# Adaptive layer norm, attention and experts on eight cores: the setup's order of loads, casts, gates and zeroing is changed

## The chip, the cores and the metric

The kernel runs on all 8 cores of one Trainium2 chip. Each core computes one of the eight sequences with the same program, on its own data, without talking to the others. The metric is the device time in microseconds of the slowest core. TensorE (PE) multiplies matrices and loads weights beside that (PEld), VectorE (DVE), ScalarE (ACT) and GpSimd (POOL) work element by element, SyncE (SP) issues loads and stores.

## The reference

One transformer block per sequence of 512 tokens with 128 features. A modulation vector of six parts is made from the conditioning `c`; it shifts and scales the two normalisations and gates the two residual branches. The attention has 16 heads of 8 features, with rotary queries and keys and a GELU on queries, keys and latents. The second half routes each token to 8 of 16 experts and adds a shared one.

```python
mod = (silu(c) @ wmod).reshape(8, 6, 1, 128)
sa, ca, ga, sb, cb, gb = (mod[:, i] for i in range(6))
ga = (2 * (ga >= 0) - 1) * maximum(abs(ga), 0.25)      # gb likewise
h = layernorm(x) * (1 + ca) + sa
x = x + ga * attention(h)       # causal, softmax(gelu(rope(q)) . gelu(rope(k)) / sqrt(8)) @ v
h = layernorm(x) * (1 + cb) + sb
x = x + gb * experts(h)         # 8 of 16 by sigmoid scores + bias, plus a shared one
```

## The kernel before

Every engine has a program of its own, in which the instructions run in the written order, and semaphores tie them together. The program has a setup, written out by hand, and a main part whose order per engine comes from `work_orders`, a planner that lists the steps with estimated durations and picks the next one by the time at which it can start and by how much work hangs on it. The main part holds the query and key stacks, scores, softmax and attention of the 16 heads (four groups of four, "quads", in two halves of the tokens), and then the experts.

The setup is what the change touches. SP issues ten loads in a row (L245 to L254): the input `xt`, the modulation `mod_sb` (conditioning column and all six weight blocks, L246), the projection weights `proj_sb` with the float identity `ident` in them, the rotary tables `trig_sb`, and the rest. VectorE zeroes `k_stack` of quad 0 (L519), takes the statistics of x (L537 to L555), normalises into `xn` (L560, four tiles), copies the modulation columns into `mods` (L570, L571) and applies them to the transposed input as `hT` (L575). Then it casts the identity to bf16 and to the matmul's float type (L577, L578), forms the signed gates in four operations (L581 to L588), makes the four rotary products (`rotate`, L593), adds those of the keys (L606), and takes the low parts of queries and keys (`low_part`, L599), which TensorE multiplies beside the high ones.

GpSimd zeroes `sel`, `vpad`, `mcol` and fills `ckv` (L272 to L275), waits for the projection weights and copies six pieces of the identity into `sel` (L283), zeroes `k_stack` of quads 1 and 2 (L286), adds the rotary products of the queries (L290), zeroes quad 3, and later multiplies weights by the gates and splits the experts' weights (L298 to L316). ScalarE makes SiLU of the conditioning (L370), evicts the gates (L377, L378) when `pe_mods` is 2, then the GELUs of queries and keys from `rot` (L382, L383), and the latents' GELU `ckv` (L388). TensorE runs fillers on a zero tile (`keep_warm`, L782) between the four modulation columns (L789), the four transposes (L795), the two gate products (L798), the four projections (L803) and the latents' projection (L804). In the main part VectorE reduces row maxima (L638) and casts them into `mcol` (L651), which TensorE turns for the softmax; GpSimd's long products run beside that.

Of the kernel before, what the change touches and what calls it, by code (L numbers as in the profile page):

```python
# [5 lines left out]
F32 = mybir.dt.float32  # L6
# [10 lines left out]
S, E = 512, 128  # L17
# [51 lines left out]
MOD_COLS = 1 + 6 * E  # L69
PROJ_W, PROJ_KV, PROJ_BQK, PROJ_BKV, PROJ_KBIAS, PROJ_IDENT = 0, 4 * P, 4 * P + DC, 4 * P + DC + 4, 4 * P + DC + 5, 4 * P + DC + 6  # L70
# [5 lines left out]
def adaln_block(nc, x, mod_in, proj_in, trig, wv, late_in, mask, wg, wu, wd, out):  # L76
    with ExitStack() as ctx:
# [86 lines left out]
        b_mod, b_gates, b_hT, b_kv, b_v = banks[:, 7, 0:4], banks[:, 6, 0:2 * E].rearrange("p (m e) -> p m e", m=2), banks[:, 0, :], banks[:, 7, :], banks[:, 6, :]  # L164
# [24 lines left out]
        mod_loaded, x_loaded, proj_loaded, trig_loaded = sem("mod_loaded"), sem("x_loaded"), sem("proj_loaded"), sem("trig_loaded")  # L189
# [54 lines left out]
        def _(sp):  # L244
            sp.dma_start(xt[:, :, :], x.rearrange("(n p) e -> p n e", p=P)).then_inc(x_loaded, 16)  # L245
            sp.dma_start(mod_sb[:, :], mod_in).then_inc(mod_loaded, 16)  # L246
            sp.dma_start(proj_sb[:, :], proj_in).then_inc(proj_loaded, 16)
            sp.dma_start(trig_sb[:, :, :], trig).then_inc(trig_loaded, 16)
            sp.dma_start(mask_sb[:, :].bitcast(U16), mask).then_inc(mask_loaded, 16)
# [6 lines left out]
            sp.wait_ge(pool_zero, 2 + QUADS)  # L256
# [111 lines left out]
        def _(act):  # L368
            act.wait_ge(mod_loaded, 16)
# [4 lines left out]


# [18 lines left out]
            def keys(g):  # L394
# [4 lines left out]
                if g:  # L399
                    act.wait_ge(pool_zero, 3 + g)  # L400
# [115 lines left out]
        def _(dve):  # L516
# [48 lines left out]
            for _ in range(NEWTON):  # L565
                newton(range(NT), *ln1)
# [709 lines left out]
```

## Time and profile before

| | |
|---|---|
| time, median of 3 runs | 126.77 us (126.33 to 126.99) |
| profiled execution, span of its slowest core (core 3) | 125.1 us; its own time is not listed beside it |
| spans of the eight cores | 123.2 to 125.1 us |
| PE busy | 113.9 us (91%) |
| DVE busy | 91.8 us (73%) |
| ACT busy | 81.1 us (65%) |
| POOL busy | 69.5 us (56%) |
| DMA | 6.03 MB, nearly all in the first 20 us |

A span runs from the first to the last instruction of a core. The page has five parts that matter here: the busy time of each engine; the span in 40 slices with the clock that TensorE was granted; the chain of work that ended last, followed back step by step; the groups of instructions with the idle time before them; and the loads with the time from issue to landing. A clock of 1.00 is 2.4 GHz and 0.50 is 1.2 GHz. An engine that waits costs time only where its wait lies on the chain.

### The profile page before, as it was taken

What the parts mean: (1) busy time and instruction counts of PE and PEld (TensorE: products, weight loads), DVE (VectorE), ACT (ScalarE), POOL (GpSimd) and SP (SyncE); (2) the same over time, 40 slices, a digit from 0 to 9 for tenths busy, and PEclk for the clock granted to TensorE, in tenths of its full rate; (3) what the DMA queues carried; (4) which work ended last, traced back from release to release, by engine and by line L of the source; (5) the groups of instructions that cost most, each with busy time, mean ns of one, the idle gap of its engine ahead of it and who ended that gap; (6) DMA issues with size and microseconds to landing.
All of it is one profiled execution on the core that took longest, in us unless ns stands there. A gap on an engine that the chain in (4) does not pass through costs nothing.

```text
span 125.1 us, 2563 instructions; the slowest of 8 cores (123.2 to 125.1 us)
## 1 busy us (share of the span) xinstructions
PE 113.9 (91%) x856; PEld 84.6 (68%) x856; DVE 91.8 (73%) x242; ACT 81.1 (65%) x199; POOL 69.5 (56%) x109
## 2 busy tenths in 40 slices
PE   5969985899859999999999999999999999999970
PEld 2256323463646666677656688899998989999960
DVE  5778985499999866757897785437876897777751
ACT  4052039999957145677664878748659977888860
POOL 8619379997897624305050230804677785556660
PEclk9986999999997799999999999999999999999998
DMA  2999992000340000000000000000000001000001
GB/s 84 161 299 308 317 337 123 0 5 3 74 96 0 0 3 5 0 0 0 0 5 0 0 5 0 3 0 5 0 0 0 3 5 42 0 0 0 5 0 42
DMA packets 2872, 6.03 MB, mean 48 GB/s; under 512 B 395, under 2 KB 2092, under 8 KB 2476
## 3 DMA queue, kind: packets, MB, share of 16 engines
q1 hardware_dynamic: 2860, 5.88, 16.2%
q8 instruction: 7, 0.11, 0.4%
q14 instruction: 5, 0.04, 0.1%
HBM read 5.09 MB, written 0.26 MB: 43 GB/s over the span
## 4 chain that ended last, share of the span: by engine, by line
PE 59%; DVE 13%; POOL 8%; issue 7%; DMA 5%; ACT 4%; SPq 1%; POOLq 1%; DVEq 0%
PE banks L868 10%; PE banks L967 9%; PE banks L882 9%; PE banks L843 8%; DMA proj_sb<-in_proj 5%; PE banks L950 5%; PE banks L952 5%; PE banks L951 5%; DVE mx L638 3%; POOL k_stack L286 3%; DVE k_stack L618 3%; PE banks L845 2%; DVE mcol L651 1%; PE banks L853 1%; ACT q_stack L392 1%
## 5 line engine op out<-in xcount | busy, mean ns | idle before, releaser
L336 POOL TENSOR_TENSOR xt<-xt,qk 128x256 f32<-128x256 f32 x33 | 24.2, 733 | 15.0 <-ACT qk L483 13.1
L638 DVE TENSOR_REDUCE mx<-banks 128x1 f32<-128x512 f32 (+3 forms) x44 | 26.6, 638 | 6.9 <-PE banks L845 6.6
L444 ACT ACTIVATE probs<-banks 128x384 f32<-128x384 f32 (+1 forms) x48 | 23.9, 526 | 11.3 <-PE banks L868 10.7
L323 POOL TENSOR_SCALAR_AFFINE_SELECT probs<-probs 128x256 f32<-128x256 f32 x32 | 12.8, 408 | 29.1 <-ACT probs L444 29.0
L967 PE MATMUL banks<-wd_raw,hid 128*128 128x128 f32 x136 | 20.7, 278 | 0.6 <-DVE hid L731 0.5
L483 ACT ACTIVATE qk<-banks,comb 128x128 f32<-128x128 f32 x62 | 19.3, 368 | 3.0 <-PE banks L967 1.3
L722 DVE SCALAR_TENSOR_TENSOR qk<-qk,banks 128x256 f32<-128x256 f32 x34 | 14.2, 417 | 8.0 <-ACT qk L468 8.0
L868 PE MATMUL banks<-qm_stack,k_stack 128*128 128x256 f32 x96 | 19.2, 301 | 0.2
L843 PE MATMUL banks<-k_stack,q_stack 128*128 128x512 f32 (+1 forms) x44 | 19.3, 468 | 0.0
L967 PEld LDWEIGHTS banks<-wd_raw,hid 128*128 128x128 f32 x136 | 17.8, 190 | 1.2 <-DVE hid L731 0.9
L731 DVE TENSOR_TENSOR hid<-qk,banks 128x256 f32<-128x256 f32 x34 | 14.2, 419 | 3.7 <-PE banks L967 1.3
L468 ACT ACTIVATE qk<-banks 128x256 f32<-128x256 f32 x34 | 13.1, 386 | 4.7 <-PE banks L952 2.6
L868 PEld LDWEIGHTS banks<-qm_stack,k_stack 128*128 128x128 f32 x96 | 14.3, 195 | 2.8 <-issue 1.2
L882 PE MATMUL banks<-probs,vpad 128*32 128x256 f32 (+1 forms) x192 | 12.6, 353 | 0.0
L782 PE MATMUL banks<-probs 128*128 128x512 bf16 x34 | 11.1, 465 | 1.3 <-DVE probs L518 1.3
L950 PE MATMUL banks<-qk_hi,wg_hi 128*128 128x256 f32 x34 | 12.1, 356 | 0.0
L845 PE MATMUL banks<-mask_sb,identb 128*128 128x128 bf16 (+2 forms) x44 | 11.5, 262 | 0.0
L843 PEld LDWEIGHTS banks<-k_stack,q_stack 128*128 128x128 f32 x44 | 8.9, 203 | 3.1 <-DVE mx L638 1.6
L952 PE MATMUL banks<-qk_hi,wu_hi 128*128 128x256 f32 x34 | 9.6, 281 | 0.0
L950 PE MATMUL banks<-qk_hi,wu_hi 128*128 128x256 f32 x34 | 9.5, 280 | 0.0
L951 PE MATMUL banks<-qk_hi,wu_lo 128*128 128x256 f32 x34 | 9.5, 280 | 0.0
L952 PE MATMUL banks<-qk_hi,wg_hi 128*128 128x256 f32 x34 | 9.5, 280 | 0.0
(126 smaller groups left out, 211.0 us busy)
## 6 DMA issues: line engine op xcount, KB each, us to landing
wg_raw<-in_wg SPq DMA_DIRECT2D x1, 1088.0 KB, 11.0
wu_raw<-in_wu SPq DMA_DIRECT2D x1, 1088.0 KB, 13.1
wd_raw<-in_wd SPq DMA_DIRECT2D x1, 1088.0 KB, 15.3
trig_sb<-in_trig SPq DMA_DIRECT2D x1, 512.0 KB, 8.4
k_stack<-trig_sb SPq DMA_DIRECT2D x4, 128.0 KB, 2.5
mod_sb<-in_mod SPq DMA_DIRECT2D x1, 384.5 KB, 5.3
proj_sb<-in_proj SPq DMA_DIRECT2D x1, 339.0 KB, 6.8
xt<-in_x SPq DMA_DIRECT2D x1, 256.0 KB, 3.1
```

Source lines behind the costliest of these rows:

```text
L336: pool.tensor_tensor(y, y, ye[:, n % 2, :], ALU.add).then_inc(pool_sum, 1)
L444: act.activation(dst, unit_tile(u)[:, 0:dst.shape[1]], ACT.Exp, scale=SCALE).then_inc(act_units, 1)
L483: ins = act.activation(ye[:, n % 2, cols], b_y(n)[:, cols], ACT.Copy, scale=comb[:, HN * h + t, e - 1:e])
L638: v.tensor_reduce(dst, tile_.rearrange("p (a c) -> p a c", a=dst.shape[1]), AX.X, ALU.max).then_inc(dve_rows, 1)
L722: v.scalar_tensor_tensor(out=th[:, n % 2, :], in0=th[:, n % 2, :], scalar=1.0, in1=b_gu(n)[:, 0:HT], op0=ALU.add, op1=ALU.mult).then_inc(d ...
L843: mm(dst, q_stack[:, g, m * P:cols], k_stack[:, g, heads[0]:heads[-1] + 1, 0:cols], start=True, stop=False, skip_group_check=True)
L868: last = mm(unit_tile(u)[:, HT * j:HT * (j + 1) - q0], k_stack[:, g, k % LANES, block * P:(block + 1) * P], qm_stack[:, quad(h, g) % 2, q0 ...
L882: last = mm(b_attn(h)[LANE * c:LANE * (c + 1), HT * gp + q0:HT * (gp + 1)], vpad[:, j, LANES * g + c, :], probs[h][:, g % 2, c, P_AT[h][j] ...
L950: mm(dst, hi[:, e, :], h2_hi[:, cols], start=(m == 0), stop=False, skip_group_check=True)
L951: mm(dst, lo[:, e, :], h2_hi[:, cols], start=False, stop=False, skip_group_check=True)
L952: last = mm(dst, hi[:, e, :], h2_lo[:, cols], start=False, stop=True, skip_group_check=True)
L967: last = mm(b_y(n)[:, P * t:P * (t + 1)], hid[:, n % 2, P * t:P * (t + 1)], wd_gb[:, n % NF, :], start=True, stop=True)
```

## The change

The loads are issued as x, projections, tables, and then the second part of the modulation; its first part, with the conditioning and the two blocks of the first normalisation, is issued by ScalarE. ScalarE zeroes `vpad`, and after its two table loads casts both identities. The second normalisation's columns and the gates are computed by TensorE behind the projections, and evicted by ScalarE ahead of its GELUs. VectorE copies the first normalisation's columns ahead of the normalised tiles, and forms the signed gates between its two low parts. GpSimd zeroes quad 1 first and quads 2 and 3 behind its rotary sum. The planner is told of the latents' GELU as a step and of other starting times. The diff, cut to its core:

```diff
             sp.dma_start(xt[:, :, :], x.rearrange("(n p) e -> p n e", p=P)).then_inc(x_loaded, 16)
-            sp.dma_start(mod_sb[:, :], mod_in).then_inc(mod_loaded, 16)
             sp.dma_start(proj_sb[:, :], proj_in).then_inc(proj_loaded, 16)
             sp.dma_start(trig_sb[:, :, :], trig).then_inc(trig_loaded, 16)
+            sp.dma_start(mod_sb[:, MOD_FIRST:MOD_COLS], mod_in[:, MOD_FIRST:MOD_COLS]).then_inc(gate_loaded, 16)
             sp.dma_start(mask_sb[:, :].bitcast(U16), mask).then_inc(mask_loaded, 16)
...
             pool.memset(sel[:, :, :, :].bitcast(F32), 0.0).then_inc(pool_zero, 1)
-            pool.memset(vpad[:, :, :, :], 0.0).then_inc(pool_zero, 1)
-            pool.memset(mcol[:, :, :].bitcast(F32), 0.0).then_inc(pool_zero, 1)
-            pool.memset(ckv[:, :], 1.0).then_inc(pool_ones, 1)
-
-            pool.wait_ge(pool_zero, 3)
+            pool.memset(k_stack[:, 1, :, :].bitcast(F32), 0.0).then_inc(pool_keys, 1)
+
+            pool.wait_ge(pool_zero, 1)
             pool.wait_ge(proj_loaded, 16)
...
-            for g in range(1, QUADS):
-                pool.memset(k_stack[:, g, :, :].bitcast(F32), 0.0).then_inc(pool_zero, 1)
-                if g == 2:
-
-                    pool.wait_ge(dve_rot, 2)
-                    pool.tensor_tensor(rot[:, 0, 0, :], rot[:, 0, 0, :], rot[:, 0, 1, :], ALU.add).then_inc(pool_rotated, 1)
-
+            pool.memset(ckv[:, :], 1.0).then_inc(pool_ones, 1)
+            pool.memset(mcol[:, :, :].bitcast(F32), 0.0).then_inc(pool_zero, 1)
+
+            pool.wait_ge(dve_rot, 2)
+            pool.tensor_tensor(rot[:, 0, 0, :], rot[:, 0, 0, :], rot[:, 0, 1, :], ALU.add).then_inc(pool_rotated, 1)
+            for g in range(2, QUADS):
+                pool.memset(k_stack[:, g, :, :].bitcast(F32), 0.0).then_inc(pool_keys, 1)
+
+            pool.wait_ge(act_zero, 1)
...
+            act.dma_start(mod_sb[:, 0:MOD_FIRST], mod_in[:, 0:MOD_FIRST]).then_inc(mod_loaded, 16)
+            act.memzero(vpad[:, :, :, :].rearrange("p n h w -> p (n h w)")).then_inc(act_zero, 1)
             act.wait_ge(mod_loaded, 16)
             act.activation(cs_cols[:, :], mod_sb[:, MOD_C:MOD_C + 1].broadcast_to([P, P]), ACT.Silu).then_inc(act_cs, 1)
             act.wait_ge(act_cs, 1)
             act.activation(idle[:, :], cs_cols[:, 0:1], ACT.Gelu)
+            act.wait_ge(proj_loaded, 16)
+            act.activation(identr[:, :], ident, ACT.Copy).then_inc(act_const, 1)
+            act.activation(identb[:, :], ident, ACT.Copy).then_inc(act_const, 1)
             act.wait_ge(pe_mods, 2)
+            act.activation(mods[:, 2:3], b_mod2[:, 0:1], ACT.Copy).then_inc(act_gates, 1)
+            act.activation(mods[:, 3:4], b_mod2[:, 1:2], ACT.Copy, bias=1.0).then_inc(act_gates, 1)
             act.activation(gates[:, :, :], b_gates, ACT.Copy).then_inc(act_gates, 1)
...
+            dve.wait_ge(pe_mods, 1)
+            v.tensor_copy(mods[:, 0:1], b_mod[:, 0:1]).then_inc(dve_mods, 1)
+            v.tensor_scalar(mods[:, 1:2], b_mod[:, 1:2], 1.0, None, ALU.add).then_inc(dve_mods, 1)
             normed(xt, range(NT), *ln1)
-            dve.wait_ge(pe_mods, 1)
-            v.tensor_copy(mods[:, 0:4:2], b_mod[:, 0:4:2]).then_inc(dve_mods, 1)
-            v.tensor_scalar(mods[:, 1:4:2], b_mod[:, 1:4:2], 1.0, None, ALU.add).then_inc(dve_mods, 1)
             dve.wait_ge(dve_mods, 2)
-
             dve.wait_ge(pe_hT, 1)
             v.tensor_scalar(hT[:, :], b_hT, mods[:, 1:2], mods[:, 0:1], ALU.mult, ALU.add).then_inc(dve_hT, 1)
-            v.tensor_copy(identb[:, :], ident).then_inc(dve_const, 1)
-            v.tensor_copy(identr[:, :], ident).then_inc(dve_const, 1)
-
-            dve.wait_ge(act_gates, 2)
-            v.tensor_scalar(sign[:, :, :], gates[:, :, :], 0.0, 2.0, ALU.is_ge, ALU.mult).then_inc(dve_gates, 1)
-            v.tensor_scalar(size[:, :, :], size[:, :, :], 0.25, None, ALU.max).then_inc(dve_gates, 1)
-            dve.wait_ge(dve_gates, 2)
-            v.scalar_tensor_tensor(out=gates[:, :, :], in0=sign[:, :, :], scalar=-1.0, in1=size[:, :, :],
-                                   op0=ALU.add, op1=ALU.mult).then_inc(dve_gates, 1)
-
-            dve.wait_ge(dve_gates, 3)
-            v.tensor_scalar(gates[:, 1, :], gates[:, 1, :], 0.5, None, ALU.mult).then_inc(dve_gates, 1)
+            def signed_gates():
+                dve.wait_ge(act_gates, 4)
...
             low_part(0)
+            signed_gates()
             low_part(1)
...
-            keep_warm(13)
+            keep_warm(12)
             pe.wait_ge(act_cs, 1)
-            for k, m in enumerate((0, 1, 3, 4)):
+            for k, m in enumerate((0, 1)):
                 last = mm(b_mod[:, k:k + 1], wmod[:, m, :], cs_cols[:, 0:1], start=True, stop=True)
             last.then_inc(pe_mods, 1)
-            keep_warm(1)
+            keep_warm(4)
             pe.wait_ge(proj_loaded, 16)
             for n in range(NT):
                 pe.wait_ge(dve_ln1, LN1_STEPS - NT + n + 1)
                 last = nc.tensor.transpose(b_hT[:, n * P:(n + 1) * P], xn[:, n, :], ident)
             last.then_inc(pe_hT, 1)
+            keep_warm(2)
+            pe.wait_ge(dve_hT, 1)
+            for k in range(4):
+                mm(b_rot(k), wqkv[:, k, :], hT[:, :], start=True, stop=True).then_inc(pe_proj, 1)
+            pe.wait_ge(dve_mods, 2)
+            mm(b_kv[0:DC, :], proj_sb[:, PROJ_KV:PROJ_BQK], hT[:, :], start=True, stop=True).then_inc(pe_proj, 1)
+            pe.wait_ge(gate_loaded, 16)
+            for k, m in enumerate((3, 4)):
+                mm(b_mod2[:, k:k + 1], wmod[:, m, :], cs_cols[:, 0:1], start=True, stop=True)
             for k, m in enumerate((2, 5)):
                 last = mm(b_gates[:, k, :], cs_cols[:, :], wmod[:, m, :], start=True, stop=True)
             last.then_inc(pe_mods, 1)
-            keep_warm(3)
-            pe.wait_ge(dve_hT, 1)
-            for k in range(4):
-                mm(b_rot(k), wqkv[:, k, :], hT[:, :], start=True, stop=True).then_inc(pe_proj, 1)
-            mm(b_kv[0:DC, :], proj_sb[:, PROJ_KV:PROJ_BQK], hT[:, :], start=True, stop=True).then_inc(pe_proj, 1)
             keep_warm(8)
...
+    ckv = add("act", 660, ("latents",), ("act", ("queries", 0)))
...
-    free = dict(pe=0, act=600, dve=3000, pool=2200, sp=0)
+    free = dict(pe=0, act=1200, dve=1800, pool=4800, sp=0)
```

On ScalarE the rows from the small GELU that loads the table (`idle`) to the first GELU of the queries, before:

```order
L373 ACTIVATE idle<-cs_cols 128x1
L377 ACTIVATE gates<-banks 128x256
L378 ACTIVATE mod_sb<-banks 128x256
L382 ACTIVATE qk<-probs 128x512
L383 ACTIVATE qk_hi<-probs 128x512
L382 ACTIVATE qk<-probs 128x512
```

and now, where the engine's opening (its load, the zeroing of `vpad` and the SiLU with a table load each) stands ahead of these:

```order
L378 ACTIVATE idle<-cs_cols 128x1
L381 ACTIVATE identr<-proj_sb 128x128
L382 ACTIVATE identb<-proj_sb 128x128
L385 ACTIVATE mods<-banks 128x1
L386 ACTIVATE mods<-banks 128x1
L387 ACTIVATE gates<-banks 128x256
L388 ACTIVATE mod_sb<-banks 128x256
L392 ACTIVATE qk<-probs 128x512
L393 ACTIVATE qk_hi<-probs 128x512
```

The two identity casts and the two columns of `mods` come in, and the gates stay ahead of the GELUs.

On TensorE the setup before (`probs` is the fillers' tile, `cs_cols,mod_sb` modulation columns, `proj_sb,xn` transposes, `mod_sb,cs_cols` gate products, `hT,proj_sb` projections):

```order
L782 MATMUL banks<-probs 128x512 x13
L789 MATMUL banks<-cs_cols,mod_sb 128x1 x4
L782 MATMUL banks<-probs 128x512
L795 MATMUL banks<-proj_sb,xn 128x128 x4
L798 MATMUL banks<-mod_sb,cs_cols 128x128 x2
L782 MATMUL banks<-probs 128x512 x3
L803 MATMUL banks<-hT,proj_sb 128x512 x4
L804 MATMUL banks<-hT,proj_sb 32x512
L782 MATMUL banks<-probs 128x512 x8
L809 MATMUL banks<-qk_hi,sel 128x512
```

and now:

```order
L792 MATMUL banks<-probs 128x512 x12
L799 MATMUL banks<-cs_cols,mod_sb 128x1 x2
L792 MATMUL banks<-probs 128x512 x4
L805 MATMUL banks<-proj_sb,xn 128x128 x4
L792 MATMUL banks<-probs 128x512 x2
L810 MATMUL banks<-hT,proj_sb 128x512 x4
L812 MATMUL banks<-hT,proj_sb 32x512
L815 MATMUL banks<-cs_cols,mod_sb 128x1 x2
L817 MATMUL banks<-mod_sb,cs_cols 128x128 x2
L792 MATMUL banks<-probs 128x512 x8
L823 MATMUL banks<-qk_hi,sel 128x512
```

The gate products and two of the four modulation columns stand behind the latents' projection, and the fillers are 12, 4 and 2 where they were 13, 1 and 3.

On VectorE from the normalised tiles to the low parts of the queries, before:

```order
L560 TENSOR_SCALAR xn<-xt,mv,rstd 128x128 x4
L570 COPY mods<-banks 128x2
L571 TENSOR_SCALAR mods<-banks 128x2
L575 TENSOR_SCALAR hT<-banks,mods 128x512
L577 CAST identb<-proj_sb 128x128
L578 CAST identr<-proj_sb 128x128
L581 TENSOR_SCALAR mod_sb<-gates 128x256
L582 TENSOR_SCALAR mod_sb<-mod_sb 128x256
L584 SCALAR_TENSOR_TENSOR gates<-mod_sb 128x256
L588 TENSOR_SCALAR gates<-gates 128x128
L593 SCALAR_TENSOR_TENSOR probs<-banks,proj_sb,trig_sb 128x512 x4
L606 TENSOR_TENSOR probs<-probs 128x512
```

and now:

```order
L580 COPY mods<-banks 128x1
L581 TENSOR_SCALAR mods<-banks 128x1
L572 TENSOR_SCALAR xn<-xt,mv,rstd 128x128 x4
L586 TENSOR_SCALAR hT<-banks,mods 128x512
L602 SCALAR_TENSOR_TENSOR probs<-banks,proj_sb,trig_sb 128x512 x4
L615 TENSOR_TENSOR probs<-probs 128x512
L608 TENSOR_TENSOR qk_lo<-qk,qk_hi 128x512
L590 TENSOR_SCALAR mod_sb<-gates 128x256
L591 TENSOR_SCALAR mod_sb<-mod_sb 128x256
L593 SCALAR_TENSOR_TENSOR gates<-mod_sb 128x256
L597 TENSOR_SCALAR gates<-gates 128x128
L608 TENSOR_TENSOR qk_lo<-qk,qk_hi 128x512
```

The casts are gone, the copies of `mods` stand ahead of the tiles, and the four gate operations stand behind the first low part.

## Rows read from the trace of the kernel before

**Rows 1.** Spans of the cores: core, span, mean granted clock of TensorE.

```profile
core 3: 125.1 us, clock 0.970
```

**Rows 2.** Chain that ended last, core 3: start us, us, what.

```profile
1.83 6.83 DMA proj_sb<-in_proj
...
10.26 3.45 POOL k_stack L286 x2
13.74 2.64 issue
...
17.71 0.63 ACT qk L382
...
22.89 0.50 PE banks L809
```

**Rows 3.** Timeline of VectorE, core 3: start us, us, line, operation, out<-in, count.

```profile
3.90 0.87 DVE L537 BATCH_NORM_STATS2 stats<-xt 128x6 f32<-128x128 f32 x4 [0.56 <-DMA xt<-in_x]
...
7.41 1.11 DVE L560 TENSOR_SCALAR xn<-xt,mv,rstd 128x128 f32<-128x128 f32 x4
8.44 0.15 DVE L570 COPY mods<-banks 128x2 f32<-128x2 f32 x1
...
9.93 0.81 DVE L575 TENSOR_SCALAR hT<-banks,mods 128x512 f32<-128x512 f32 x1 [1.28 <-PE banks L795]
...
10.66 3.17 DVE L577 CAST identb<-proj_sb 128x128 bf16<-128x128 f32 x1
...
13.81 0.27 DVE L581 TENSOR_SCALAR mod_sb<-gates 128x256 f32<-128x256 f32 x1
...
14.93 2.72 DVE L593 SCALAR_TENSOR_TENSOR probs<-banks,proj_sb,trig_sb 128x512 f32<-128x512 f32 x4
```

**Rows 4.** Timeline of TensorE on core 0, 7.5 to 15.5 us.

```profile
7.51 1.05 PE L789 MATMUL banks<-cs_cols,mod_sb 128*128 128x1 f32 x8 [0.52 <-ACT cs_cols L370]
...
9.26 0.66 PE L795 MATMUL banks<-proj_sb,xn 128*128 128x128 f32 x4 [0.47 <-DMA proj_sb<-in_proj]
9.76 0.61 PE L798 MATMUL banks<-mod_sb,cs_cols 128*128 128x128 f32 x4
...
10.90 3.70 PE L803 MATMUL banks<-hT,proj_sb 128*128 128x512 f32 x8
...
15.51 1.90 PE L782 MATMUL banks<-probs 128*128 128x512 bf16 x8
```

**Rows 5.** Groups of ScalarE by form: busy us, mean ns, idle before.

```profile
L435 ACT ACTIVATE wg_hi<-wg_raw 128x768 fp32r<-128x768 f32 x2 | 1.7, 845 | 0.0
...
L373 ACT ACT_TABLE_LOAD x1 | 1.3, 1283 | 0.0
```

**Rows 6.** Timeline of ScalarE, core 3, 10.7 to 11.4 us.

```profile
10.71 0.38 ACT L377 ACTIVATE gates<-banks 128x256 f32<-128x256 f32 x1 [2.31 <-PE banks L798]
10.99 0.38 ACT L378 ACTIVATE mod_sb<-banks 128x256 f32<-128x256 f32 x1
```

**Rows 7.** Loads: queue, count, KB, us from issue to landing.

```profile
mod_sb<-in_mod SPq DMA_DIRECT2D x1, 384.5 KB, 5.3
...
xt<-in_x SPq DMA_DIRECT2D x1, 256.0 KB, 3.1
```

**Rows 8.** Stretches, core 3: busy per engine, then granted clock, DMA share, GB/s.

```profile
3.00:3.50 0.50, 0.50 (x3) 0.22 (x2) 0.34 (x1) 0.00 (x0) 0.50 (x1) 1.00 1.68 280
...
9.00:10.00 1.00, 1.00 (x6) 1.00 (x5) 0.07 (x1) 0.00 (x0) 1.00 (x6) 0.50 1.02 287
...
40.00:42.00 2.00, 2.00 (x9) 1.39 (x8) 1.97 (x4) 0.49 (x1) 1.40 (x3) 0.50 0.00 0
```

**Rows 9.** The `mcol` cast: all eight (ns min/median/max), then two of the timeline.

```profile
L651 DVE CAST mcol<-mx x8: 165/174/1005, 29.4 to 71.3; 128x8 fp32r<-128x8 f32 x8
...
32.74 0.64 DVE L651 CAST mcol<-mx 128x8 fp32r<-128x8 f32 x1
...
35.55 1.00 DVE L651 CAST mcol<-mx 128x8 fp32r<-128x8 f32 x1
```

More of the change, by code:

```diff
@@ L254, in _ @@
             sp.dma_start(wd_raw[:, :, :], wd).then_inc(wd_loaded, 16)
-            sp.wait_ge(pool_zero, 2 + QUADS)
+            sp.wait_ge(pool_keys, QUADS - 1)
+            sp.wait_ge(dve_zero, 1)
             sp.wait_ge(act_units, unit_no["keys", QUADS - 1] + 1)
@@ L383, in _, with latents @@
                 act.activation(qk_hi[:, t, :], rot[:, t, 0, :], ACT.Gelu).then_inc(act_hi, 1)
-                if t == 1:
-                    act.wait_ge(pe_proj, 5)
-                    act.wait_ge(pool_ones, 1)
-                    act.activation(ckv[0:DC, :], b_kv[0:DC, :], ACT.Gelu, bias=proj_sb[0:DC, PROJ_BKV:PROJ_BKV + 1]).then_inc(act_ckv, 1)
+            def latents():
+                act.wait_ge(pe_proj, 5)
+                act.wait_ge(pool_ones, 1)
+                act.activation(ckv[0:DC, :], b_kv[0:DC, :], ACT.Gelu, bias=proj_sb[0:DC, PROJ_BKV:PROJ_BKV + 1]).then_inc(act_ckv, 1)
             def queries(g):
@@ L399, in keys @@
                 if g:
-                    act.wait_ge(pool_zero, 3 + g)
+                    act.wait_ge(pool_keys, g)
                 for c in ACT_LANES:
@@ L488, in _ @@
                     queries(step[1])
+                elif step[0] == "latents":
+                    latents()
                 elif step[0] == "keys":
@@ L575, in _ @@
             v.tensor_scalar(hT[:, :], b_hT, mods[:, 1:2], mods[:, 0:1], ALU.mult, ALU.add).then_inc(dve_hT, 1)
-            v.tensor_copy(identb[:, :], ident).then_inc(dve_const, 1)
-            v.tensor_copy(identr[:, :], ident).then_inc(dve_const, 1)
-            dve.wait_ge(act_gates, 2)
-            v.tensor_scalar(sign[:, :, :], gates[:, :, :], 0.0, 2.0, ALU.is_ge, ALU.mult).then_inc(dve_gates, 1)
-            v.tensor_scalar(size[:, :, :], size[:, :, :], 0.25, None, ALU.max).then_inc(dve_gates, 1)
-            dve.wait_ge(dve_gates, 2)
-            v.scalar_tensor_tensor(out=gates[:, :, :], in0=sign[:, :, :], scalar=-1.0, in1=size[:, :, :],
-                                   op0=ALU.add, op1=ALU.mult).then_inc(dve_gates, 1)
-            dve.wait_ge(dve_gates, 3)
-            v.tensor_scalar(gates[:, 1, :], gates[:, 1, :], 0.5, None, ALU.mult).then_inc(dve_gates, 1)
+            def signed_gates():
+                dve.wait_ge(act_gates, 4)
+                v.tensor_scalar(sign[:, :, :], gates[:, :, :], 0.0, 2.0, ALU.is_ge, ALU.mult).then_inc(dve_gates, 1)
+                v.tensor_scalar(size[:, :, :], size[:, :, :], 0.25, None, ALU.max).then_inc(dve_gates, 1)
+                dve.wait_ge(dve_gates, 2)
+                v.scalar_tensor_tensor(out=gates[:, :, :], in0=sign[:, :, :], scalar=-1.0, in1=size[:, :, :],
+                                       op0=ALU.add, op1=ALU.mult).then_inc(dve_gates, 1)
+                dve.wait_ge(dve_gates, 3)
+                v.tensor_scalar(gates[:, 1, :], gates[:, 1, :], 0.5, None, ALU.mult).then_inc(dve_gates, 1)
             def rotate(k):
@@ L645, in split_max @@
                 if q == 0:
-                    dve.wait_ge(pool_zero, 3)
+                    dve.wait_ge(pool_zero, 2)
                 else:
@@ L1090, in work_orders @@
     flat = add("sp", 5000, ("keys",), act_k)
-    pe_v = add("pe", 872, ("values",), ("pe", ("keys", 0)))
+    ckv = add("act", 660, ("latents",), ("act", ("queries", 0)))
+    pe_v = add("pe", 872, ("values",), ("pe", ("keys", 0)), ckv)
     dve_v = add("dve", 660, ("values",), pe_v)
```

16 lines of the change are left out of this document (9 added, 7 removed).

## Prediction

> **What bounds the kernel now.** I read the spans of the cores first, then the chain that ended last, and followed its first 18 us on each engine. The slowest core is core 3, at 125.1 us of span [rows 1]. Its chain begins with the landing of the projection weights at 8.66 us (1.83 + 6.83), goes over GpSimd's zeroing of `k_stack` and a gap called "issue" of 2.64 us, and comes to ScalarE's first GELU of the queries at 17.71 us [rows 2]. What hides in the memsets and the gap is seen on VectorE [rows 3]: `hT` is done at 10.74 us (9.93 + 0.81), and then the identity cast lasts until 13.83 us, just behind the end of GpSimd's second memset (10.26 + 3.45 = 13.71). Four gate operations fill 13.81 to 14.93, and four rotations follow (2.72 us). They could have followed the projections: on core 0 these start at 10.90 and last 3.70 us [rows 4]. So the casts cost the chain some two microseconds. From 37 us on TensorE is nearly always busy, and what comes sooner at the first GELU can come sooner at the end.
>
> **The casts leave VectorE.** Both go to ScalarE, which has nothing to do there: ahead of the gates at 10.71 it waits 2.31 us [rows 6]. An eviction of 256 columns lasts 0.38 us there, so two casts of 128 columns cost at most 0.76, all in that gap. The memsets of `k_stack` 2 and 3 go behind the rotary sum. VectorE then rotates as soon as the projections arrive: with the last one at about 14, the last rotation (0.68, a quarter of 2.72) ends near 14.7. GpSimd's part of the rotary sum needs only the first two and is done by about 14.2. By this part alone the first GELU would start at 14.3.
>
> **The gates take its place.** This is the step that decides. ScalarE waits for `pe_mods` at 2 before it evicts the gates, and its GELUs stand behind these in its program. TensorE now gives that second count only after the four projections, the latents' projection, two columns of modulation and the two gate products. So the new path is: x, normalisation, `hT`, all of TensorE's block, the gates on ScalarE, GELU. Worked out from x:
>
> - x lands at 3.9 (0.8 + 3.1) [rows 3, 7]. The first third of the modulation is now issued on ScalarE's queue at the same time. x and the modulation, 256 KB and 384.5 KB one behind the other, landed at 3.9 and 6.6 (1.3 + 5.3) [rows 7], so 384.5 KB took 2.7 us. Another 128.5 KB ahead of x's last bytes costs 0.9 by that, and nothing where it goes behind x. The rate in the half microsecond while they ran was 280 GB/s [rows 8], by which it is 0.46. I take 0.3, between that row and nothing: x at 4.2.
> - From the first statistic to the first normalised tile 3.51 (7.41 less 3.90). The two small copies now stand ahead of the tiles: 0.2 (0.15 for one, overlapped; bounds 0.15 and 0.3). The tiles take 1.11 [rows 3]. That gives 9.0.
> - The last transpose with its waits 0.4 (four in a row last 0.66 [rows 4]), then `hT` 0.81 and 0.05 to TensorE: 10.3.
> - From the first projection to the filler behind the latents' projection 4.6 (15.51 less 10.90). Two one-column products 0.5 (four took 1.05), two gate products 0.6 [rows 4]: 16.0.
> - On ScalarE two one-column evictions at 0.1 to 0.15 from start to start, and two of 0.38 that overlap by 0.1 [rows 6]: 0.85. GELU at 16.85 against 17.71. **The gain is 0.86 us.**
>
> What else must be on time. The projection weights have 256 KB less ahead of them, so at the 2.7 us for 384.5 KB they land 1.8 sooner at best, at about 7; the tiles are ready later than that. ScalarE's opening holds a DMA issue (0.4), a table load (1.28), a zeroing of 2048 columns (768 columns take 0.845, so at most 2.25 by proportion), another table load (1.28) and the SiLU (0.3) [rows 5]: from 0.8 that is 6.4, and the two products end at 7.0. VectorE wants them at 7.7, so the cover is 0.7 us; beyond it each microsecond falls on the path. The rest of the modulation has the same bytes ahead as the tables had, and is wanted only at about 15. On VectorE the gate operations (1.1 us) now stand between the two low parts. The first low part can run at 18.1, the second is done by 20.7; the first key matmul stood at 22.89 [rows 2] and moves to 22.0, so that costs nothing. GpSimd's product with the gates moves by tenths, with no reader near.
>
> In the query and key stage the latents' GELU goes behind two query evictions and one weight split goes later. That frees ScalarE by up to one split (0.845) ahead of the keys, but VectorE's keys wait for TensorE there, so I take nothing. Up to 37 us VectorE binds and takes the shift as it is. **Sum:** −0.86. The profiled execution has only its span, 125.1 us; 126.77 is the median of the runs, 1.7 us more, which I take as what lies around a span. Forecast: 126.77 − 0.86 = 125.9 us.
>
> **The port.** VectorE's small `mcol` cast lasts 0.17 us at its fastest and typically, and 0.64 and 1.00 us at 32.74 and 35.55, beside GpSimd's long products [rows 9]. The Trainium skill, "SBUF — State Buffer", § SBUF: two separate sides, calls the port pair that GpSimd and a two-port VectorE operation share an exclusive lock, held for a whole instruction; the trace agrees, by the identity cast of 3.17 us above all. As the change moves VectorE's casts by most of a microsecond against GpSimd's queue, these waits are drawn anew. They cost 0.47 + 0.83 = 1.30 now. The bounds are nothing and, for two, one memset's length each (3.45 for two, so 3.4). I keep 1.3 as the value between, and both ends as rivals.
>
> Against the early load there is a rule too: the Trainium skill, "DMA: Bandwidth & Descriptors", § Issuing engines are not separate DMA queues, says that transfers issued by different engines run on the same 16 engines and interleave. By that x pays for all of the modulation's first part, and the sum would be −0.7 instead of −0.86; no row of before has a load on ScalarE's queue.
>
> **Rivals.**
> - *TensorE at half clock in the projections.* Core 3 had a granted clock of 0.50, that is 1.2 GHz, at 9 to 10 us and again at 40 to 42 [rows 8]. On core 0 the transposes lasted 0.66 us in all, at the full clock [rows 4]. Before, transposes and fillers fell into the slow stretch; from 10.3 on it would be projections. Each microsecond of it costs half a microsecond: 0.5 to 1. That leaves 0 to −0.3, about 126.6 us. For it: the clock now falls just there. Against: the gap ahead of the modulation is shorter, and four fillers stand behind it where one stood.
> - *One cast waits in full*: 1.7 for 0.47, so −0.86 + 1.2, about 127.1.
> - *Both casts wait in full*, and the change ends slower: 3.4 for 1.30 is +2.1, less 0.86: +1.2, 128.0 us. It decides, past 0.5%, once the two waits reach 2.8 us together. That GpSimd has long products there speaks for it; that both casts must come just behind a product's start speaks against.
> - *Neither waits*: −0.86 − 1.30, 124.6 us. GpSimd's order changes, one gated product goes behind the masks.
> - *The gates don't hold the GELUs*, the change doing all that its first part promises: GELU at 14.3, −3.4, 123.4. The order of ScalarE's program speaks against it.
>
> **How the numbers follow.** Forecast 0.50; half clock 0.18; one full wait 0.10; both 0.08; neither 0.12; gates no bound 0.02. A measurement of this kernel can tell about 0.5%, 0.63 us. Faster (below 126.14): 0.12 + 0.02 + 0.41 of the forecast's 0.50, whose own range is 125.3 to 126.4: 0.55. Slower (above 127.40): 0.08, and 0.05 for half clock and a full wait together: 0.13. Same: 0.32. The range reaches from 124.6 to 127.2: it leaves out both full waits, their slow neighbour, and the far end of the fast cases.
>
> **What the profile after would show.** First GELU of the queries on ScalarE at 16.3 to 17.3, right behind its own gates, with GpSimd's sum done by 14.5; the rotations spread out behind the projections; no cast of 128 columns over 0.5 us; projections from about 10.3; x at 3.9 to 4.4. If GELU comes sooner and the end doesn't, the two `mcol` casts between 31 and 36 us or the clock between 36 and 43 us have it. The prediction is wrong if the statistics start after 4.8, if the SiLU starts after 7, or if the projections run at 1.2 GHz.

## The result and the profile after

| | before | after |
|---|---|---|
| time, median of 4 runs each | 126.57 us (126.33 to 126.99) | 128.89 us (128.16 to 129.52) |
| ratio after / before | | 1.0159 (95% interval 1.0113 to 1.0205) |
| span of the slowest core | 125.1 us (core 3) | 127.7 us (core 5) |
| first GELU of the queries on the eight cores, median | 17.8 us (17.42 to 18.28) | 19.4 us (17.19 to 19.81) |
| from that GELU to the end of the span, median | 106.5 us (105.75 to 107.39) | 106.5 us (106.41 to 107.89) |

The change makes the kernel 1.1 to 2.1% slower; the forecast of 125.9 us, its range and its sign missed. The last two rows say where: the GELUs start 1.6 us later in the median, and nearly all else is as long as it was. On the slowest core, which sets the time, the GELU is 2.1 us later (19.81 for 17.71) and what follows 0.5 longer (107.9 for 107.4). In some executions groups of cores run at a clock of 0.83 throughout (in all of those with the first part on SP's queue, with 12 and 4 fillers, and of the two under "Together"), and in five of the ten with the zeroings moved and the products paced single cores at 0.92 to 0.94 (129.47 to 133.21 us); all these are left out, and an experiment that is then without a timed run is judged by the median span of its remaining cores.

The spans of the best and the worst core:

```profile
core 2: 123.6 us, clock 0.999
...
core 5: 127.7 us, clock 0.973
```

The chain that ended last, core 5 (start, us, what):

```profile
0.81 4.60 DMA xt<-in_x
5.43 0.88 DVE stats L549 x4
...
11.67 5.40 PE banks L810 x8
...
19.96 0.51 ACT qk L392
...
34.68 1.79 DVE mcol L661
```

It begins with x now, where [rows 2] began with the projection weights, and the projections and one small cast stand in it.

The loads, core 5 (queue, count, KB, us from issue to landing), which answer to [rows 7]:

```profile
xt<-in_x SPq DMA_DIRECT2D x1, 256.0 KB, 4.6
...
mod_sb<-in_mod ACTq DMA_DIRECT2D x1, 128.5 KB, 4.0
```

Both are issued at 0.8. x needs 4.6 us where it needed 3.1. On the eight cores the statistics start at 4.43 to 5.61, before at 3.72 to 4.20.

The timeline of core 5, to be read beside [rows 3, 4, 6]:

```profile
5.43 0.87 DVE L549 BATCH_NORM_STATS2 stats<-xt 128x6 f32<-128x128 f32 x4 [2.09 <-DMA xt<-in_x]
5.78 0.31 ACT L375 ACTIVATE cs_cols<-mod_sb 128x128 f32<-128x128 f32 x1
...
7.71 0.29 ACT L382 ACTIVATE identb<-proj_sb 128x128 bf16<-128x128 f32 x1
...
9.18 1.12 DVE L572 TENSOR_SCALAR xn<-xt,mv,rstd 128x128 f32<-128x128 f32 x4
...
9.87 0.81 PE L805 MATMUL banks<-proj_sb,xn 128*128 128x128 f32 x4 [2.24 <-DVE xn L572]
...
11.67 5.40 PE L810 MATMUL banks<-hT,proj_sb 128*128 128x512 f32 x8 [0.55 <-DVE hT L586]
...
15.78 1.26 POOL L290 TENSOR_TENSOR probs<-probs 128x512 f32<-128x512 f32 x1 [6.13 <-DVE probs L602]
...
18.44 0.69 PE L817 MATMUL banks<-mod_sb,cs_cols 128*128 128x128 f32 x4
...
19.17 0.17 ACT L385 ACTIVATE mods<-banks 128x1 f32<-128x1 f32 x1 [11.16 <-PE banks L817]
...
19.81 0.65 ACT L392 ACTIVATE qk<-probs 128x512 f32<-128x512 f32 x1
```

The identity casts last 0.29 us each on ScalarE. GpSimd's half of the rotary sum ends at 17.04 (15.78 + 1.26), and the GELU waits until 19.81 behind ScalarE's own evictions. TensorE had idled for 2.24 us ahead of the transposes, and the projections last 5.40. The granted clock is half in nearly all of them, as in the third row (40 to 42 us):

```profile
12.00:14.00 2.00, 2.00 (x4) 0.77 (x3) 0.67 (x1) 0.00 (x0) 0.00 (x0) 0.56 0.93 275
14.00:16.00 2.00, 2.00 (x4) 0.77 (x3) 0.83 (x2) 0.00 (x0) 0.22 (x1) 0.58 0.93 357
...
40.00:42.00 2.00, 2.00 (x9) 1.36 (x9) 1.93 (x5) 0.39 (x1) 1.91 (x2) 0.50 0.02 4
```

Six cores have projections of 4.82 to 5.40 us; cores 1 and 2 have them at full clock. Core 2 (123.6 us) shows the same program with both troubles small:

```profile
4.43 0.87 DVE L549 BATCH_NORM_STATS2 stats<-xt 128x6 f32<-128x128 f32 x4 [1.09 <-DMA xt<-in_x]
...
8.95 0.81 PE L805 MATMUL banks<-proj_sb,xn 128*128 128x128 f32 x4 [0.77 <-DVE xn L572]
...
10.74 3.70 PE L810 MATMUL banks<-hT,proj_sb 128*128 128x512 f32 x8 [0.55 <-DVE hT L586]
...
17.19 0.65 ACT L392 ACTIVATE qk<-probs 128x512 f32<-128x512 f32 x1
```

Last, the small casts on core 5 beside GpSimd's products, which answer to [rows 9]:

```profile
31.30 0.17 DVE L661 CAST mcol<-mx 128x8 fp32r<-128x8 f32 x1
...
34.60 1.83 POOL L313 TENSOR_TENSOR wg_lo<-wg_raw,wg_hi 128x768 fp32r<-128x768 f32 x1 [0.78 <-ACT wg_hi L445]
...
34.68 1.78 DVE L661 CAST mcol<-mx 128x8 fp32r<-128x8 f32 x1
...
38.77 0.21 DVE L661 CAST mcol<-mx 128x8 fp32r<-128x8 f32 x1
```

On every core the second cast lasts 1.74 to 1.78 us and ends 0.02 to 0.04 us behind the product that began just ahead of it. But the third, 1.00 before, is short. Core 2, whose clock stays full there in both kernels, takes 10.04 us from the first cast to the fourth (28.67 to 38.71) and took 10.13 before (29.11 to 39.24). This stretch is as slow as it was, in another form.

### The profile page after: what moved, and what is told of

Same layout as the page of the kernel before. It is cut to its first block, busy times and chain, and to the rows that moved or that the text cites. A ratio compares the mean times of both kernels' runs of the same rounds, so it can differ in the third digit from the quotient of the medians.

```text
span 127.7 us, 2573 instructions; the slowest of 8 cores (123.6 to 127.7 us)
## 1 busy us (share of the span) xinstructions
PE 115.6 (91%) x859; PEld 84.4 (66%) x859; DVE 89.4 (70%) x240; ACT 84.8 (66%) x205; POOL 67.9 (53%) x108
## 4 chain that ended last, share of the span: by engine, by line
PE 64%; DVE 17%; issue 5%; ACT 4%; DMA 4%; POOL 3%; POOLq 1%; DVEq 0%
PE banks L882 9%; PE banks L981 9%; PE banks L896 9%; PE banks L857 7%; PE banks L964 5%; PE banks L966 5%; PE banks L965 5%; PE banks L810 4%; DMA xt<-in_x 4%; DVE mx L648 3%; DVE k_stack L628 3%; PE banks L859 2%; DVE mcol L661 2%; PE banks L867 1%; ACT q_stack L402 1%
## 5 line engine op out<-in xcount | busy, mean ns | idle before, releaser
L493 ACT ACTIVATE qk<-banks,comb 128x128 f32<-128x128 f32 x62 | 19.4, 369 | 3.0 <-PE banks L981 1.3
L857 PE MATMUL banks<-k_stack,q_stack 128*128 128x512 f32 (+1 forms) x44 | 18.6, 452 | 0.1
L981 PEld LDWEIGHTS banks<-wd_raw,hid 128*128 128x128 f32 x136 | 17.8, 190 | 1.2 <-DVE hid L741 0.9
L792 PE MATMUL banks<-probs 128*128 128x512 bf16 x37 | 12.1, 467 | 1.3 <-DVE probs L530 1.3
```

The lines of the kernel that those rows point to most:

```text
L493: ins = act.activation(ye[:, n % 2, cols], b_y(n)[:, cols], ACT.Copy, scale=comb[:, HN * h + t, e - 1:e])
L857: mm(dst, q_stack[:, g, m * P:cols], k_stack[:, g, heads[0]:heads[-1] + 1, 0:cols], start=True, stop=False, skip_group_check=True)
L981: last = mm(b_y(n)[:, P * t:P * (t + 1)], hid[:, n % 2, P * t:P * (t + 1)], wd_gb[:, n % NF, :], start=True, stop=True)
```

## The experiments

"The changed kernel" and "the kernel before" name what each starts from. Over all runs the median span of a core is 125.85 us for the changed kernel and 124.0 for the one before.

**The load beside x.** Taken off ScalarE's queue in the changed kernel, and issued by SP between x and the projection weights:

```diff
             sp.dma_start(xt[:, :, :], x.rearrange("(n p) e -> p n e", p=P)).then_inc(x_loaded, 16)
+            sp.dma_start(mod_sb[:, 0:MOD_FIRST], mod_in[:, 0:MOD_FIRST]).then_inc(mod_loaded, 16)
...
-            act.dma_start(mod_sb[:, 0:MOD_FIRST], mod_in[:, 0:MOD_FIRST]).then_inc(mod_loaded, 16)
```

> The changed kernel, but the first part of the modulation is issued by SyncE between x and the projection weights and not by ScalarE. Theory A (the load on ScalarE's queue takes engine time from x): x lands at 3.8 to 4.2 us again instead of 4.4 to 5.6, every core's statistics start about 1.2 us sooner, the gap of TensorE ahead of the transposes shrinks by as much, and the time falls by 1.2 to 2.5 us, to 126.4 to 127.7. Theory B (x is late because the projection weights now follow it): x stays at 4.4 to 5.6 and the time at 128.9. The weights should land some 0.3 us later than in the changed kernel by either.

The statistics start at 3.62 to 4.09 on four cores and at 4.82 to 4.97 on the other four. Over all traces they start at 4.35 to 6.01 where the block is issued beside x (48 cores, median 5.0), at 3.62 to 5.02 where it is issued right behind it (24 cores, median 4.1), and at 3.62 to 4.32 with the loads in the former order (24 cores, median 3.9). So in the median the load beside x costs it 0.9 us. The median core is at 124.75 us, 1.1 under the changed kernel's. Core 0, the earliest:

```profile
3.62 0.87 DVE L549 BATCH_NORM_STATS2 stats<-xt 128x6 f32<-128x128 f32 x4 [0.28 <-DMA xt<-in_x]
...
9.61 3.70 PE L810 MATMUL banks<-hT,proj_sb 128*128 128x512 f32 x8 [0.55 <-DVE hT L586]
```

Its first GELU is at 16.06 and its span 122.5. With the same load one place further back (behind the projection weights):

> The changed kernel with no load on ScalarE's queue: SyncE issues x, the projection weights, the first part of the modulation, the tables. Theory A (a load issued beside x delays it): x lands at 3.7 to 4.2 on all cores. Theory B (the projection weights right behind x delay it): 4.4 to 5.6 on all or most, as in the changed kernel. SiLU waits for its part until about 7.5 us by either, so the columns and the tiles behind them can be later than x alone makes them.

x came at 3.74 to 4.85, but the SiLU only at 6.91 to 8.47, and the median core stands at 125.45: what x wins, the conditioning loses.

The other way round, the kernel before with its whole modulation load on ScalarE's queue:

```diff
-            sp.dma_start(mod_sb[:, :], mod_in).then_inc(mod_loaded, 16)
...
+            act.dma_start(mod_sb[:, :], mod_in).then_inc(mod_loaded, 16)
             act.wait_ge(mod_loaded, 16)
```

> The kernel before, with its whole modulation load (384.5 KB) issued by ScalarE at the same time as x by SyncE, so that projection weights follow x on SyncE's queue. Theory A (what is issued beside x takes from x): x lands at 4.4 to 5.6 us instead of 3.7 to 4.2. Theory B (x is late when the projection weights follow it on its own queue): the same, so the run below is to be read with it. If x stays at 3.7 to 4.2, neither holds.

```profile
mod_sb<-in_mod ACTq DMA_DIRECT2D x1, 384.5 KB, 7.0
...
xt<-in_x SPq DMA_DIRECT2D x1, 256.0 KB, 7.7
```

The statistics start at 6.48 to 9.02 us, far beyond the 4.4 to 5.6 expected, the spans are 127.1 to 131.0, and its one run took 133.03 us. The fair comparison for this run is the one above, with the projection weights behind x too and nothing beside it: there the statistics start at 4.4 in the median, here at 8.3. So 384.5 KB beside x cost it 3.9 us, where the forecast had 2.7 for them. From the first GELU to the end this kernel takes 105.8 to 107.4 us, as the kernel before does: what the start loses comes out whole at the end.

**The clock in the projections.** The changed kernel with more fillers:

```diff
-            keep_warm(4)
+            keep_warm(12)
...
-            keep_warm(2)
+            keep_warm(4)
```

> The changed kernel with 12 fillers instead of 4 between the modulation columns and the transposes and 4 instead of 2 behind the transposes, so that TensorE does not stand idle before the projections. Theory A (the slower part of the loss is the clock, which falls because TensorE waits there for the late x): the granted clock stays at 1.00 from 11 to 16 us on all or nearly all cores, eight projection passes last 3.7 us instead of 4.8 to 5.4, and the time falls by about 1.5 us, to 127.4. Rival (the clock falls there whatever TensorE does ahead): the projections last 5.3 us on most cores and the time is 128.9 or a little more.

Timeline of TensorE, core 5, where x is as late as anywhere:

```profile
5.62 0.87 DVE L549 BATCH_NORM_STATS2 stats<-xt 128x6 f32<-128x128 f32 x4 [2.29 <-DMA xt<-in_x]
...
9.94 0.99 PE L805 MATMUL banks<-proj_sb,xn 128*128 128x128 f32 x4 [0.27 <-DVE xn L572]
...
11.91 3.70 PE L810 MATMUL banks<-hT,proj_sb 128*128 128x512 f32 x8
```

All eight cores have projections of 3.70 us with x at 4.36 to 5.62, and the median core is at 124.8 us, 1.05 less. So the half clock is a cost of its own and goes with TensorE's idle time, not with x itself. A smaller dose, 8 and 3 fillers, was to give a time:

> The changed kernel with 8 and 3 filler matmuls where it has 4 and 2, between the statistics and the projections. Theory (the projections run at half clock since TensorE idles up to 2.2 us ahead of them): they take 3.7 us on most cores instead of 4.8 to 5.4, the first GELU comes about 1.2 us earlier on those, and the time is about 127.5. Rival (the clock there costs nothing at the end, or falls later instead): projections 3.7 and the time still 128.5 to 129.2.

Seven of eight cores have 3.70, and the median core is at 124.75. The time stays inconclusive: the only run that counts took 128.46 us, which is nearer to the rival's 128.5 to 129.2 than to the 127.5 of the theory.

**The gates behind the GELUs.** In the changed kernel ScalarE evicts the gates behind its four GELUs, and VectorE signs them behind both low parts (`signed_gates` behind `low_part(1)`, not shown):

```diff
+            for t in range(2):
+                act.wait_ge((pool_rotated, dve_rotated)[t], 1)
+                act.activation(qk[:, t, :], rot[:, t, 0, :], ACT.Gelu).then_inc(act_gelu, 1)
+                act.activation(qk_hi[:, t, :], rot[:, t, 0, :], ACT.Gelu).then_inc(act_hi, 1)
             act.wait_ge(pe_mods, 2)
```

> The changed kernel, with ScalarE's wait for the gate products and its four evictions moved behind its four GELUs, and VectorE's signed gates behind both low parts. Theory A (the gates ahead of the GELUs are on the path): the first GELU starts at the end of GpSimd's rotary sum, 2.0 to 2.7 us sooner on each core than now, the GELU of the keys at the end of VectorE's sum, 1.2 to 1.8 us sooner, and the time falls by 1.3 to 2 us, to 127.0 to 127.6. Rival (the path is set by the late projections, and the next work of ScalarE waits for the keys' sum anyway): the time falls by less than 0.5 us.

127.8 us, a ratio to the kernel before of 1.0055 (1.0017 to 1.0092). The first GELU starts at the end of GpSimd's sum, on core 5 so:

```profile
14.11 1.27 POOL L290 TENSOR_TENSOR probs<-probs 128x512 f32<-128x512 f32 x1 [4.88 <-DVE probs L602]
...
15.41 0.63 ACT L386 ACTIVATE qk<-probs 128x512 f32<-128x512 f32 x1 [7.40 <-POOL probs L290]
```

The gates do hold the GELUs in the changed kernel. But only 1.1 to 1.3 us arrive at the end (by the time and by the ratio), for 2.2 at the median GELU: from the first GELU to the end it is now 107.4 instead of 106.4, of which 1.0 is lost before the first `k_stack` operation (6.77 us behind the GELU instead of 5.78), where the evictions stand now.

**The casts and the zeroing alone.** The kernel before, with GpSimd's three zeroings behind its rotary sum and nothing else:

```diff
+            pool.wait_ge(dve_rot, 2)
+            pool.tensor_tensor(rot[:, 0, 0, :], rot[:, 0, 0, :], rot[:, 0, 1, :], ALU.add).then_inc(pool_rotated, 1)
             for g in range(1, QUADS):
                 pool.memset(k_stack[:, g, :, :].bitcast(F32), 0.0).then_inc(pool_zero, 1)
-                if g == 2:
-
-                    pool.wait_ge(dve_rot, 2)
-                    pool.tensor_tensor(rot[:, 0, 0, :], rot[:, 0, 0, :], rot[:, 0, 1, :], ALU.add).then_inc(pool_rotated, 1)
```

> The kernel before, with one part of the change alone: GpSimd's three memsets of k_stack stand behind its rotary sum. Theory A (VectorE's identity casts waited for GpSimd's memsets): both casts on VectorE last under 0.5 us instead of 2.8 to 3.6, the rotations follow the projections, the first GELU starts at about 16 instead of 17.4 to 18.3, and the time falls by 1.3 us or so, to 125.3. Rival (the casts are slow by themselves, or the wait only moves elsewhere, to the rows of quad 1 that need its memset): the casts last about 3 us still, or the first keys of quad 1 wait, and the time stays within 0.4 us of 126.6.

On core 3 the identity cast falls from 3.17 to 0.22 us without leaving VectorE: it waited for the memsets.

```profile
10.57 0.22 DVE L575 CAST identb<-proj_sb 128x128 bf16<-128x128 f32 x1
```

The first GELU comes at 13.94 to 16.53 instead of 17.42 to 18.28. And the time is about 127.5 us, ratio 1.0034 (0.9986 to 1.0082): none of it is left. Core 3 shows where it went:

```profile
27.45 1.81 POOL L308 TENSOR_TENSOR wu_lo<-wu_raw,wu_hi 128x768 fp32r<-128x768 f32 x1
...
28.09 1.21 DVE L649 CAST mcol<-mx 128x8 fp32r<-128x8 f32 x1
...
29.23 1.80 POOL L314 TENSOR_TENSOR wd_raw<-wd_raw,gates 128x768 f32<-128x768 f32 x1
29.33 1.73 DVE L651 TENSOR_TENSOR mcol<-mx,mcol 128x8 fp32r<-128x8 f32 x1
```

Two instructions of 8 elements per partition last 1.21 and 1.73 us beside two products. From the GELU to the end it is 108.0 to 108.8 us, in the median 2.1 more than before; on four cores the granted clock also falls to 0.50 at 34 to 36 us.

**The products paced.** If a small instruction waits because a product began just ahead of it, the product must begin behind it. GpSimd waits for VectorE's pair of `mcol` instructions ahead of the third, fourth and fifth product of the kernel just shown (a count of 2, 4, 6), and ahead of the fifth and sixth of the changed kernel (4, 6):

```diff
+            products = 0
             for step in orders["pool"]:
...
+                if step[0] in ("low_weights", "gated_weights"):
+                    if products in {4: 4, 5: 6}:
+                        pool.wait_ge(dve_mcol, {4: 4, 5: 6}[products])
+                    products += 1
```

> The kernel before with GpSimd's three zeroings of k_stack behind the rotation, and with GpSimd's third, fourth and fifth product of the weights held until VectorE has finished the pair of mcol instructions that stands before it. Theory (the small mcol instructions on VectorE wait for a whole GpSimd product that has begun just ahead of them): the first pair, 1.21 + 1.73 us without the pacing, falls to 0.2 + 0.2, the last cast from 1.2 to 1.5 to under 0.5, and the kernel gains what the earlier GELUs gave back, some 1.5 us: 125.5 to 126.3, below the kernel before. Rival (the wait only moves: the held products are late for TensorE, or begin beside the next cast): the sum of the mcol instructions stays above 4 us or TensorE waits for a low part, and the time is 127 or more.

> The changed kernel with GpSimd's fifth and sixth product of the weights held until VectorE's second and third pair of mcol instructions are done. Theory (the second mcol cast is long because a GpSimd product begins right ahead of it): it falls from 1.74 to 1.78 us to under 0.3 on all cores and the time falls by 1.0 to 1.5, to 127.4 to 127.9. Rival (the next cast or the next tensor instruction takes the wait over, or the low part comes late): the cast is short, another one long, and the time stays at 128.5 to 129.2.

The changed kernel so paced takes 126.81 us, ratio to the kernel before 0.9991 (0.9951 to 1.0032). That is 2.1 under the changed kernel, by the time and by the ratio, and above the 1.0 to 1.5 expected. Core 5:

```profile
32.93 0.17 DVE L666 CAST mcol<-mx 128x8 fp32r<-128x8 f32 x1
33.13 0.17 DVE L668 TENSOR_TENSOR mcol<-mx,mcol 128x8 fp32r<-128x8 f32 x1
...
33.39 1.83 POOL L313 TENSOR_TENSOR wg_lo<-wg_raw,wg_hi 128x768 fp32r<-128x768 f32 x1 [1.32 <-DVE mcol L668]
```

The product waits 1.32 us, the cast nothing, and no other engine is late for it: from the GELU to the end it is 104.6 to 104.7 us on all eight cores, against 106.4 to 107.9. The first GELU is where it was (17.68 to 20.01). None of the eight has a fall of the clock between 34 and 48 us. The kernel also gives a measure, within one execution, of the clock in the projections:

```profile
core 3: 122.3 us, clock 1.000
core 4: 122.6 us, clock 0.995
...
core 6: 124.4 us, clock 0.986
core 7: 124.2 us, clock 0.985
```

Cores 1, 3, 4 and 5 have projections of 3.70 us and spans of 122.3 to 122.7; cores 0, 2, 6 and 7 have 5.13 to 5.40 and 124.2 to 124.6. x came at 4.73 to 5.39 on the first four and at 4.74 to 5.61 on the others. The means are 1.8 us apart, of which 0.2 stands there when `hT` begins; the half clock costs 1.6.

The kernel with the zeroings moved gained less by its pacing: ratio 0.9983 (0.9937 to 1.0029), where it had 1.0034, some 0.6 us for the 1.5 expected, and the two intervals overlap, so that even this gain is not shown. The instructions of its first three pairs last 0.18 us at most, but the wait shows up later (core 5):

```profile
41.30 1.55 POOL L308 TENSOR_TENSOR wu_lo<-wu_raw,wu_hi 128x640 fp32r<-128x640 f32 x1
...
41.40 1.50 DVE L656 TENSOR_TENSOR mcol<-mx,mcol 128x8 fp32r<-128x8 f32 x1
```

Seven cores end at 121.3 to 123.0 us, and core 6, whose clock falls to 0.50 at 42 us, at 124.4. On cores 4 and 7 the same instruction lasts 2.93 and 2.92 us. The theory holds at the instructions that were paced, the rival at the end.

**Together.** The order on SP's queue and 7 and 4 fillers:

> The changed kernel with two cures at once: the first part of the modulation issued by SyncE right behind x, and 7 and 4 fillers instead of 4 and 2 ahead of the projections. Theory A (a late x and a clock that falls behind it make the whole loss against the forecast): projections at full clock on all cores (3.7 us), first GELU at 16 to 18 us, and about 1.5 to 2 us less than the changed kernel's 128.9, so 127.0 or a little below, level with the kernel before. Rival (the loss also has a third term, a full wait of the second mcol cast, 1.76 us, that stays): no better than 127.0, and the cast at 31 to 35 us still lasts 1.7 us.

All eight cores have 3.70 us. Over its six runs only four cores can be compared: 122.7, 123.4, 123.8 and 127.6 us. On cores 2 and 3 the second cast still lasts 1.76 and 1.77 us, as the rival said. With the gates behind the GELUs as well:

> As the run above, and ScalarE's four evictions of columns and gates behind its GELUs, VectorE's signed gates behind both low parts. Theory A: GELUs start with the rotary sums, 1.3 to 2.4 us sooner than with the gates ahead, and the time falls to 125.0 to 126.0, below the kernel before. Rival (everything that comes sooner at the GELU is given back to waits of VectorE's small casts on GpSimd's products and to a slower clock around 40 us): 126.5 to 127.

GELUs at 13.86 to 16.29, four cores that can be compared at 121.5 to 125.2; on core 2 two casts last 0.96 and 1.22 us. Neither gives a time, and whether the two cures add up is not shown. The version that beats both kernels has the gates behind the GELUs and the pacing:

> The changed kernel with both corrections that single runs bear out: the gates behind the GELUs, which took 1.0 off the changed kernel by itself, and the two GpSimd products paced behind VectorE's mcol pairs, which took 2.1 off. Theory (the two costs lie at different places of one chain and add up): the first GELU comes with GpSimd's sum, the second cast is under 0.3, and the time is about 125.8, clearly under the kernel before it. Rival (the earlier GELUs move VectorE's and GpSimd's work against each other, as they did with the zeroings moved, and another cast or the clock at 38 to 44 us takes the gain): 126.6 to 127.3, no better than with the pacing alone.

125.66 us (7 runs, 125.36 to 126.48), ratio to the kernel before 0.9897 (0.9859 to 0.9934). All second casts last 0.17 or 0.18, and the spans are 120.8 to 123.8 us. The two gains add up (1.1 to 1.3 and 2.1 alone, 3.2 to 3.3 together), though six cores still have projections of 4.31 to 5.77 and x still comes at 4.40 to 5.68.

## Why the prediction was wrong

**Right.** The casts leave VectorE: 0.29 us each, in ScalarE's gap. "The gates take its place": the GELUs start behind the evictions, 2.3 to 2.8 us after GpSimd's sum. ScalarE's opening was on time (SiLU done at 6.09, forecast 6.4), the projection weights came at 6.2 to 7.4 (about 7), the statistics-to-tiles stretch took 3.75 us (3.71), and the evictions 0.64 (0.85). On core 2, where x comes at 4.43 and the clock is full, GELU follows 12.76 us behind x; the sum has 16.85 − 4.2 = 12.65. The chain's links were right, two of its terms were not.

**Failed, first: "I take 0.3 ... x at 4.2".** It came at 4.43 to 5.61. I priced 128.5 KB by a bandwidth, with nothing to 0.9 as the bounds, and took a value near nothing. x is 0.5 to 1.7 us later than the former 3.9, on five cores beyond the upper bound. Over all traces the load beside x costs 0.9 in the median, three times the term of the sum and as much as its upper bound. The Trainium skill, "DMA: Bandwidth & Descriptors", § Issuing engines are not separate DMA queues, says that such transfers interleave on the same engines. That x pays, the runs confirm (0.9 us for the small load, 3.9 for the large one); the −0.7 worked out from it was still far too mild.

**Failed, second: "from the first projection to the filler behind the latents' projection 4.6".** The half clock stood beside it only as a rival at 0.18, and came true on six cores of eight: projections of 4.82 to 5.40 instead of 3.70. On core 5 it was 6.3 us from the first projection to the next block of matmuls (11.67 to 17.97) for the 4.6. The 4.6 was read from core 0, one of the two cores whose clock was full there before. On core 3, the slowest, the transposes and the gate products took 1.12 and 1.06 us for core 0's 0.66 and 0.61, and the projections began at 11.74, a full 1.0 us behind `hT`:

```profile
8.70 1.12 PE L795 MATMUL banks<-proj_sb,xn 128*128 128x128 f32 x4 [0.47 <-DMA proj_sb<-in_proj]
9.61 1.06 PE L798 MATMUL banks<-mod_sb,cs_cols 128*128 128x128 f32 x4
10.46 1.45 PE L782 MATMUL banks<-probs 128*128 128x512 bf16 x3
11.74 3.60 PE L803 MATMUL banks<-hT,proj_sb 128*128 128x512 f32 x8
```

Core 5 splits the miss: GELU at 19.81 instead of 16.85, 2.96 late, of which 1.37 stood there when the projections began (11.67 instead of 10.3) and 1.70 came in them; the rest is 0.1 the other way. With the 0.5 by which the rest of the span grew that makes about 3.5 us for this execution, of 129.52 us; the median, 128.89, is 3.0 over the 125.9. Two of the prediction's three signs of being wrong are there: statistics after 4.8 on five cores, and projections at 1.2 GHz.

I had weighed this rival with x on time: the idle time ahead of the transposes is 2.24 us on core 5, the fillers having ended long before the late x had passed VectorE. The two failures are in part one chain: with the load behind x six of eight cores have projections of 3.70 us, and with more fillers all eight have them though x is as late as before. Before, TensorE ran at half clock at 10 to 12 us on six cores as well, but GpSimd's zeroings and the casts hid that until 17.4; the change took the cover away, and I had priced the rival at 0.5 to 1 us where it costs 1.6. To half clock and a full wait together, which is what came, I had given 0.05.

**Missed, third: the small cast.** "One cast waits in full" had 0.10 and came true on all eight cores, 1.76 for 0.64. But its price of +1.2 did not: the third cast fell from 1.00 to 0.21, so that the stretch from the first to the fourth cast stayed at 10.0 to 10.1 us. Taking these waits away is worth 1.9 us between GELU and end, but they are a cost that the changed kernel shares with the one before, not the cause of the difference. They also show why the first GELU is no sure measure of gain: with the zeroings moved alone it came 2.6 us sooner in the median, and 2.1 of that went here. The Trainium skill, "SBUF — State Buffer", § SBUF: two separate sides, has the port pair locked for a whole instruction. The rows agree, in that the cast ends with the product; the page's rule was right. My guess that the waits would be "drawn anew" around 1.3 us was near in the total and not in its parts: over the 0.17 of a free cast the second and third now wait 1.65 us together, for 1.30 before.

The clock at 36 to 44 us falls on cores 1 and 5 (before on 3 and 6) and costs those 1.4 us; on core 5 it meets the late start, and that makes it the slowest core. What brings it on was not tried by itself. Open as well: why on four of eight cores x comes at 4.8 to 5.0 even with nothing beside it on another queue. The cures of the first two failures, the moved load and the fillers, are shown on single cores; neither gave a time below that of the kernel before.

## What to carry to other kernels

A load issued beside the one that the critical path waits for delays that one, here by 0.9 us for half its bytes and by 3.9 for one and a half times its bytes; issue it behind, and price it from a run. Read a stage's cost on the core that sets the time: the core that was read here ran this stage at full clock, six others did not. When a load or a wait is moved, ask what TensorE does until its data come: idle time there is paid again as half clock in the long matmuls behind it. Where VectorE's small instructions wait for GpSimd's long ones, an earlier start alone can bring nothing; try to hold the long instruction until the small pair is through, and look for the next pair that waits (2.1 us here in one kernel, and no gain that can be told from nothing in the other).

## What the runs showed of the hardware that was not expected

- A VectorE cast of 8 elements per partition lasts 0.17 us, and 1.78 when a GpSimd product of 1.83 us began 0.08 us ahead of it; a `TENSOR_TENSOR` of the same size does the same (1.73). With the product held behind the pair 2.1 us came off the time, the largest timed gain of a single edit.
- A load of 256 KB took 2.9 to 3.4 us over the cores with 384.5 KB behind it on its own queue, 2.8 to 4.1 with 128.5 KB and then the projection weights behind it, 3.6 to 4.8 with 128.5 KB issued on another queue at the same moment, and 5.7 to 8.2 with 384.5 KB.
